# Node stage: the bias and the zero-sum row folded into the projection's 256 products, without separate bias products

### Which function is being tuned?

```python
xn = _layernorm(x, axis=-1)                  # (6250, 256): each row sums to 0
xt = jnp.matmul(x, weight).reshape(-1, heads, out_ch)        # graph attention, x is xn here
alpha_l = jnp.einsum('ehd,hd->eh', xt[row], attn_l)
alpha_r = jnp.einsum('ehd,hd->eh', xt[col], attn_r)
...
qkv = (x @ Wqkv.T + bqkv).reshape(B, N, 3, H, D)             # mixer, x is xn here
q, k, v = (qkv[0], qkv[1], qkv[2])
qn = _normalize(q) * (scale * temperature)
kn = _normalize(k) * scale
vN = v1 / N
kv_mod = jnp.einsum('bhni,bhnj,bhne->bhije', kn, kn, vN)     # second order sums over all nodes
kv = jnp.einsum('bhnd,bhne->bhde', kn, vN)
```

### What does the change do?

Each row of xn sums to zero, so the last channel is minus the sum of the others, and x @ W equals the sum over 255 channels of x times (W row minus last W row). The kernel now subtracts the last row of every weight from the others (DVE, before the first tile), writes only 255 columns of xn, keeps a 1.0 in the 256th, and puts the bias in the 256th row of the weights of q, k and v. For the graph weight that row becomes zero by the subtraction. The two bias products a tile, their operands and their preparation are gone. Loads: each of the three parts of the q, k, v weights is now three transfers in place of one, and four weight rows, broadcast over 128 partitions, take the place of the three broadcast biases.

```diff
--- before.py
+++ after.py
@@ -182,9 +182,7 @@
         w_hi = sb("w_hi", [128, 2, WC], F32R)
         w_lo = sb("w_lo", [128, 2, WC], F32R)
 
-        b_raw = q_full[:, 40:43, :].rearrange("p t d -> p (t d)")
-        b_two = sb("b_two", [128, 3 * D], F32R)
-        ones64 = sb("ones64", [128, PT], F32R)
+        w_last = q_full[:, 40:44, :].rearrange("p t d -> p (t d)")
         temp_p = sb("temp_p", [128, 3, G])
         eps_t = sb("eps_t", [PT, 1])
         FILLS_A, BI_A = 24, 4
@@ -280,11 +278,18 @@
                     sp.dma_start(x_all[:, t, :], x_v[:, t, :]).then_inc(s_x[t], 16)
                 wqkv = wqkvT.rearrange("(k p) n -> p k n", p=128)
                 sp.dma_start(w_raw[:, :, W_XT:W_XT + D], wg.rearrange("(k p) n -> p k n", p=128)).then_inc(s_w, 16)
-                sp.dma_start(w_raw[:, :, W_K:W_K + D], wqkv[:, :, D:2 * D]).then_inc(s_wk, 16)
+
+                def load(at, c0, done):
+
+                    sp.dma_start(w_raw[:, 0, at:at + D], wqkv[:, 0, c0:c0 + D]).then_inc(done, 16)
+                    sp.dma_start(w_raw[0:127, 1, at:at + D], wqkv[0:127, 1, c0:c0 + D]).then_inc(done, 16)
+                    sp.dma_start(w_raw[127:128, 1, at:at + D], bqkv[c0:c0 + D].partition_broadcast(1)).then_inc(done, 16)
+
+                load(W_K, D, s_wk)
                 sp.wait_ge(s_x[0], 16)
                 sp.dma_start(x_all[:, 2, :], x_v[:, 2, :]).then_inc(s_x[0], 16)
-                sp.dma_start(w_raw[:, :, 0:D], wqkv[:, :, 0:D]).then_inc(s_wqv, 16)
-                sp.dma_start(w_raw[:, :, D:2 * D], wqkv[:, :, 2 * D:3 * D]).then_inc(s_wqv, 16)
+                load(0, 0, s_wqv)
+                load(D, 2 * D, s_wqv)
                 for t in (3, 4, 5):
                     sp.wait_ge(s_x[t % 2], 16 * (t // 2))
                     sp.dma_start(x_all[:, t, :], x_v[:, t, :]).then_inc(s_x[t % 2], 16)
@@ -319,8 +324,12 @@
                 pool.memset(ss[:, :, 0:H, 1:2], (EPS / SCALE) ** 2).then_inc(s_init, 1)
                 pool.memset(ss[:, :, H:2 * H, 1:2], EPS ** 2).then_inc(s_init, 1)
                 pool.memset(kv[:, :, :, 0:1], 1.0).then_inc(s_init, 1)
-                for at, c0 in ((2 * D, D), (0, 0), (D, 2 * D)):
-                    pool.dma_start(b_raw[:, at:at + D], bqkv[c0:c0 + D].partition_broadcast(128)).then_inc(s_bias, 16)
+                pool.memset(xn[:, :, D - 1:D], 1.0).then_inc(s_init, 1)
+                wqkv = wqkvT.rearrange("(k p) n -> p k n", p=128)
+                pool.dma_start(w_last[:, W_XT:W_XT + D], wg[D - 1].partition_broadcast(128)).then_inc(s_bias, 16)
+                for at, c0 in ((3 * D, D), (0, 0), (D, 2 * D)):
+                    pool.dma_start(w_last[:, at:at + D], wqkvT[D - 1, c0:c0 + D].partition_broadcast(128)
+                                   ).then_inc(s_bias, 16)
                 for n, a in enumerate((src, dst)):
                     pool.dma_start(idx_raw[:, n, :], a.rearrange("(t p) -> t p", p=PT)).then_inc(s_ild, 16)
                 pool.wait_ge(s_temp, 16 * H)
@@ -349,7 +358,7 @@
                 act.dma_start(cst[:], consts).then_inc(s_cst, 16)
                 for n, a in enumerate((attn_r, attn_l)):
                     act.dma_start(attn[:, n, :], a.partition_broadcast(128)).then_inc(s_w, 16)
-                act.wait_ge(s_init, 6)
+                act.wait_ge(s_init, 7)
                 act.activation(norm[:, 0, 0:1], eps_t[:], ACT.Sqrt).then_inc(s_init, 1)
 
                 def step(t, u, div):
@@ -366,7 +375,7 @@
                     if inside(t + 2, TILES):
                         act.wait_ge(s_nmr, t + 3)
                         wait(act, s_tp, t + 1)
-                        act.activation(xn[:, u, :], x_all[:, t + 2, :], ACT.Identity, bias=nmr[:, u:u + 1],
+                        act.activation(xn[:, u, 0:D - 1], x_all[:, t + 2, 0:D - 1], ACT.Identity, bias=nmr[:, u:u + 1],
                                        scale=rstd[:, u:u + 1]).then_inc(s_xn, 1)
                     if inside(t, TILES):
                         act.wait_ge(s_qvmm, t + 1)
@@ -399,14 +408,11 @@
                                        p_t[u][:, 0:2 * PT], ACT.Copy).then_inc(s_hi, 1)
                 step(-3, 1, lambda d, n: (d - 3) // n)
                 step(-2, 0, lambda d, n: (d - 2) // n)
-                act.wait_ge(s_wk, 16)
+                act.wait_ge(s_prep, 7)
                 act.activation(w_hi[:, :, W_K:W_K + D], w_raw[:, :, W_K:W_K + D], ACT.Copy).then_inc(s_whi, 1)
                 step(-1, 1, lambda d, n: (d - 1) // n)
-                act.wait_ge(s_prep, 5)
                 act.activation(attn_cols(w_hi), attn_cols(w_raw), ACT.Copy).then_inc(s_whi, 1)
-                act.wait_ge(s_bias, 48)
-                act.activation(b_two[:], b_raw, ACT.Copy).then_inc(s_whi, 1)
-                act.wait_ge(s_wqv, 32)
+                act.wait_ge(s_prep, 9)
                 act.activation(w_hi[:, :, 0:2 * D], w_raw[:, :, 0:2 * D], ACT.Copy).then_inc(s_whi, 1)
                 act.activation(w_hi[:, :, W_XT:W_XT + D], w_raw[:, :, W_XT:W_XT + D], ACT.Copy).then_inc(s_whi, 1)
                 run(act, 0, TILES, step)
@@ -422,19 +428,13 @@
             @block.tensor
             def _(pe):
                 pe.wait_ge(s_cst, 16)
-                pe.wait_ge(s_init, 6)
-
-                def project(to, u, c0, n, done, bias=None):
+                pe.wait_ge(s_init, 8)
+
+                def project(to, u, c0, n, done):
 
                     passes = [(xT, w, k) for k in range(2) for xT, w in ((xT_hi, w_hi), (xT_hi, w_lo), (xT_lo, w_hi))]
                     for i, (xT, w, k) in enumerate(passes):
                         last = i == len(passes) - 1
-                        if last and bias:
-                            at, width, first = bias
-                            if first:
-                                pe.wait_ge(s_whi, 3)
-                                pe.wait_ge(s_prep, 8)
-                            pe.matmul(to[:, 0:width], ones64[:], b_two[:, at:at + width], start=False, stop=False)
                         mm = pe.matmul(to, xT[:, u, k, :], w[:, k, c0:c0 + n], start=i == 0, stop=last)
                     mm.then_inc(done, 1)
 
@@ -469,17 +469,17 @@
                         wait(pe, s_kk, KK * (t - 1))
                         if first:
                             pe.wait_ge(s_whi, 2)
-                            pe.wait_ge(s_prep, 7)
-                        project(p_k[u][0:PT, 0:D + GH], u, W_K, D + GH, s_kmm, (2 * D, D, first))
+                            pe.wait_ge(s_prep, 11)
+                        project(p_k[u][0:PT, 0:D + GH], u, W_K, D + GH, s_kmm)
+                        if first:
+                            pe.wait_ge(s_whi, 3)
+                            pe.wait_ge(s_prep, 12)
+                        wait(pe, s_qc, t)
+                        wait(pe, s_v, t)
+                        project(p_qv[0:PT, :], u, 0, 2 * D, s_qvmm)
                         if first:
                             pe.wait_ge(s_whi, 4)
-                            pe.wait_ge(s_prep, 9)
-                        wait(pe, s_qc, t)
-                        wait(pe, s_v, t)
-                        project(p_qv[0:PT, :], u, 0, 2 * D, s_qvmm, (0, 2 * D, False))
-                        if first:
-                            pe.wait_ge(s_whi, 5)
-                            pe.wait_ge(s_prep, 10)
+                            pe.wait_ge(s_prep, 13)
                         project(p_t[u][0:PT, XT0:XT0 + TW], u, W_XT, TW, s_xtmm)
                         if first:
                             turn_idx()
@@ -577,17 +577,24 @@
                 step(-4, 0, lambda d, n: (d - 4) // n)
                 step(-3, 1, lambda d, n: (d - 3) // n)
                 step(-2, 0, lambda d, n: (d - 2) // n)
-                dve.wait_ge(s_cst, 16)
-                dve.tensor_scalar(ones64[:], cst[:, 0:PT], 0.0, 1.0 / 64, ALU.mult, ALU.add).then_inc(s_prep, 1)
                 dve.wait_ge(s_w, 48)
+                dve.wait_ge(s_bias, 64)
+                xt_w = w_raw[:, :, W_XT:W_XT + D]
+                dve.tensor_tensor(xt_w, xt_w, w_last[:, W_XT:W_XT + D].unsqueeze(1).to_broadcast([128, 2, D]),
+                                  ALU.subtract).then_inc(s_prep, 1)
                 for a in range(2):
                     aw = attn[:, a, :].unsqueeze(1).to_broadcast([128, 2, D])
                     c = (W_R, W_L)[a]
                     dve.wait_ge(s_prep, 1 + 2 * a)
-                    dve.tensor_tensor(attn_w, w_raw[:, :, W_XT:W_XT + D], aw, ALU.mult).then_inc(s_prep, 1)
+                    dve.tensor_tensor(attn_w, xt_w, aw, ALU.mult).then_inc(s_prep, 1)
                     dve.wait_ge(s_prep, 2 + 2 * a)
                     dve.tensor_reduce(w_raw[:, :, c:c + GH], attn_w.rearrange("p k (h d) -> p k h d", h=GH), AX_X,
                                       ALU.add).then_inc(s_prep, 1)
+                for at, last, width, done, n in ((W_K, 3 * D, D, s_wk, 48), (0, 0, 2 * D, s_wqv, 96)):
+                    dve.wait_ge(done, n)
```

(10 more changed lines are left out.)

### What did one profiled run look like?

The page is one execution under the profiler, slowest core; times in us unless marked ns, Lnnn a source line. Parts: engine busy times, 40 slices in busy tenths (PEclk is TensorE's granted clock), DMA queues, the critical chain, the costliest instruction groups (busy, mean ns, idle before and its releaser), DMA issues. The chain is left out here.

```text
span 1230.9 us, 29597 instructions
## 1 busy us (share of the span) xinstructions
PE 1106.4 (90%) x9709; PEld 883.6 (72%) x9709; DVE 966.6 (79%) x2218; ACT 733.9 (60%) x1713; POOL 678.5 (55%) x663
## 2 busy tenths in 40 slices
PE   5999999999499999989999899627999999999992
PEld 4776776776377767666676677517999998998992
DVE  5999999999479898889989997734766776876863
ACT  4566565565387566656666666314666666666662
POOL 4888888888376677676776767430032231232233
PEclk8999999999699999999999999957999999999997
DMA  3222222221411111111111114113132332332200
GB/s 114 79 75 73 76 76 73 76 71 40 58 32 36 37 43 44 36 43 42 43 43 39 40 42 123 44 45 122 46 87 65 94 96 66 95 95 73 68 16 16
DMA packets 70324, 76.37 MB, mean 62 GB/s; under 512 B 29998, under 2 KB 59439, under 8 KB 70134
## 3 DMA queue, kind: packets, MB, share of 16 engines
q1 hardware_dynamic: 42784, 55.50, 15.1%
q0 software_dynamic: 26896, 19.11, 6.6%
q10 hardware_dynamic: 576, 0.90, 0.3%
HBM read 42.22 MB, written 35.80 MB: 63 GB/s over the span
## 5 line engine op out<-in xcount | busy, mean ns | idle before, releaser
L867 ACT ACTIVATE sq<-p_sel 128x500 f32<-128x500 f32 (+1 forms) x425 | 225.6, 578 | 84.4 <-PE p_sel L946 83.0
L1342 POOL DMA_INDIRECT out<-res,token x64 | 98.6, 1540 | 305.5 <-DVE res L1515 271.3
L334 POOL TENSOR_TENSOR feat<-qk_ext 125x544 f32<-125x544 f32 x150 | 178.8, 1222 | 7.2 <-ACT qk_ext L364 6.7
L946 PE MATMUL p_sel<-q_hlT,sel 128*128 128x250 f32 x800 | 176.1, 323 | 5.6 <-ACT sq L867 5.5
L1460 DVE TENSOR_TENSOR h_lo<-h,h_hi 128x492 fp32r<-128x492 f32 x128 | 84.9, 667 | 99.1 <-ACT h_hi L1368 98.6
L946 PEld LDWEIGHTS p_sel<-q_hlT,sel 128*128 128x128 f32 x800 | 122.7, 193 | 48.9 <-ACT sq L867 31.8
L1439 PE MATMUL p_o<-w_hi,h_hi 128*123 128x256 f32 x512 | 146.0, 285 | 0.9 <-DVE h_lo L1460 0.8
L1439 PE MATMUL p_o<-w_hi,h_lo 128*123 128x256 f32 x512 | 143.8, 281 | 0.0
L1439 PE MATMUL p_o<-w_lo,h_hi 128*123 128x256 f32 x512 | 143.7, 281 | 0.0
L1364 ACT ACTIVATE h<-p_h,b_now 128x492 f32<-128x492 f32 x128 | 85.1, 665 | 76.8 <-PE p_h L1416 69.5
L534 DVE TENSOR_TENSOR feat<-p_k,qk_ext 125x2176 f32<-125x2176 f32 x50 | 121.2, 2424 | 9.0 <-issue 6.9
(11 more groups left out here) (220 smaller groups left out, 2935.6 us busy)
## 6 DMA issues: line engine op xcount, KB each, us to landing
q_all<-in_w SPq DMA_DIRECT2D x16, 1024.0 KB, 9.7
slots<-blank SPq DMA_DIRECT2D x24, 334.4 KB
slot_rows<-slots SPq DMA_DIRECT2D x16, 501.6 KB
table<-t_st SPq DMA_DIRECT2D x50, 127.0 KB
x_all<-in_x SPq DMA_DIRECT2D x50, 125.0 KB
out<-row SPq DMA_DIRECT2D x25, 250.0 KB
out<-res,token POOLq DMA_INDIRECT x64, 5.2
q_all<-in_b SPq DMA_DIRECT2D x1, 984.0 KB
```

Source lines behind the costliest of these rows:

```text
L334: pool.tensor_tensor(products(u, h, h + 1), held_k(u, h, h + 1), shifted_k(u, h, h + 1), ALU.mult).then_inc(s_kkp, 1)
L867: act.activation(o, p_sel[k % 3][:, 0:n], ACT.Square).then_inc(s_sqd, 1)
L946: mm = pe.matmul(bank[:, c * NP:(c + 1) * NP], sel[:, (head % 2) * CH + ch, :], q_hlT[:, p, head // 2, :], start=True, stop=True)
L1342: pool.indirect_dma_start(out, bass.IndirectOffsetOnAxis(ap=token[:, (2 * p + b - 2) % 4, i:i + 1], axis=0), res[:, b, i, :], None, bounds ...
```

### How fast was the old version?

| | before |
|---|---|
| time, median of 3 runs | 1233.45 us (1227.94 to 1236.71) |
| the profiled execution's own time | 1232.67 us |
| span of the profile | 1230.9 us |
| granted clock of PE, mean | 0.959 |
| busy in the whole span | PE 90%, PEld 72%, DVE 79%, ACT 60%, POOL 55% |
| busy us in the 20 us from 20 to 40 | PE 19.38, DVE 17.49, ACT 11.65, POOL 16.15 |
| busy us in the 60 us from 160 to 220 | PE 60.00, DVE 54.73, ACT 36.20, POOL 49.77 |
| the same from 280 to 340 | PE 42.93, DVE 40.90, ACT 28.82, POOL 36.49 |

### Did it help?

Change in run time: +0.77%.

| | before | after |
|---|---|---|
| time, median of 10 runs each | 1231.86 us (1227.94 to 1236.71) | 1241.21 us (1240.38 to 1243.71) |
| ratio to before | | 1.0077, 95% interval 1.0060 to 1.0094 |
| span of the profile, granted clock | 1230.9 us, 0.959 | 1239.6 us, 0.959 |
| DVE's first product of line 534 (2176 columns) starts at | 20.93 us | 34.20 us |
| DVE starts on the finished sums, the end of the node stage | 311.47 us | 325.87 us |

The kernel became 9.35 us slower, 0.8%, just outside the forecast range. The pace of the loop of the node stage did not change. These are the lines of the kernel after that answer to the earlier trace rows: two of the timeline of DVE (start us, us, engine, line, operation, idle before), then waits from 100 to 330 us (total, times, longest), the one of PE for the kernel before as well.

The account below looks back on a forecast made before the run. DVE, not PE, was taken to set the pace of the node stage's loop. Loop 0, end of the stage -1.5 us, start +2 us: about +0.5 us, so 1234 us, range 1224 to 1241 in 8 cases of 10.

Parts of the forecast that it names:

- The account of the loop: Node stage loop: DVE sets the pace at 11.61 us for two tiles, so the 40 loop tiles give nothing.
- the start-up: Start of the node stage: added subtractions and loads, less what is saved there, together cost +2 us.
- the longer list of loads: Start of the node stage: more small weight loads may cost up to 1 us.
- the 0.36 us a tile of removed PE work: Node stage, PE: bias products into p_qv (0.24 us) and p_k (about 0.12 us), 18 us in 50 tiles.
- The two waits at the end of the stage: Last tiles of the node stage: two DVE waits ended by ScalarE, and so PE's projection, go, -1.5 us.
- Five subtractions and the rest of the preparation: Before the first tile, DVE: PE's first projection, waiting for w_lo until 18.12, starts some 2 to 3 us later.
- two products less on that tile: First tile of the node stage, PE at a lower clock: the missing bias products give back about 0.6 us.
- the terms given for it, 2.9 less 1.1 us: DVE at the start: five subtractions cost about 2.9 us; a constant and the bias split go, about 1.1 us.
- The strongest way to the other side: Node stage: PE and DVE coupled through buffers two deep, nearly all 0.36 us a tile return; faster by over 1%: chance 0.10.

### Why was the prediction wrong?

The forecast was 1234 us with a range of 1224 to 1241, some 0.5 us over the kernel before; measured was 1241.21 us, against 1231.86 us before. The account of the loop was right. The step that failed is a term of the start-up: the longer list of loads was given up to 1 us and cost 10.9 us of the kernel's time, more than the whole slowdown. That the time came out so near the range, and within the 1% that had most of the chance, is no merit of the forecast, as the cause was not in it.

**The main cause: three weight loads of 127 rows.** To leave the last row free for the bias, the new kernel loads the second half of the k, q and v weights as 127 rows of 1 KB in place of 128. While such a load is under way (13 to 18 us), the trace shows 24 GB/s and the hardware queue on 6.9% of 16 DMA engines, about one engine; the old kernel moved 267 GB/s from 6 to 11 us. SyncE's issue behind each of them, the instruction that starts the next transfer, took 6.23, 5.50 and 4.89 us in place of some 0.3 to 0.8. The next node tile arrived at 16.62 us in place of 12.12, the q and v weights were complete only at 28.34 us (ScalarE split them at 16.87 in the old kernel), and DVE's first long product started at 34.20 us in place of 20.93. The Trainium skill, page DMA: Bandwidth & Descriptors, section "Why a DMA increments its semaphore by 16 and not by 1", states a rule for this: a transfer is spread over the largest number of engines up to 16 that divides the slowest dimension of both its sides that is not of size 1, so 128 partitions go to 16 engines and 127 to one. The trace agrees, with its 1.1 engines.

The runs show it from both sides. With the 127 rows cut into 112 and 15, and otherwise only the counts waited for adapted, the new kernel took 1230.27 us, against 1232.06 for the old kernel run beside it (ratio to before 0.9988, interval 0.9970 to 1.0007), and the first product started at 23.46 us. With each of the old kernel's three weight loads cut into 128, 127 and 1 rows, and otherwise only such counts adapted, it took 1244.39 us against 1232.06 (ratio 1.0094, interval 1.0062 to 1.0127), and the first product started at 32.90 us. The single bias row is not to blame, though its issue is the one that looks long: with these rows issued by ScalarE, all three took 1.15 us together, SyncE was held at the next transfer instead (4.78 us at a node tile, 5.51 us at weights of 128 rows), and the time was 1243.06 us. Nor are the added subtractions: the new kernel with the loads cut into 112 and 15 has all of them, the old kernel with 127 rows has none.

Point by point:

- *DVE sets the pace of the loop, so the 0.36 us a tile of removed PE work are worth nothing there.* Right as far as PE goes. The period of two tiles was 11.61 us before and 11.60 us after, and 11.61 us in the old kernel without the bias products. PE's waits for GpSimd in front of the sums rose from 1.6 to 11.4 us (9.7 us in the old kernel without the products). PE had been busy for 60.00 of 60 us, which looked like the limit and was not. That DVE, at 54.73 of 60, is the limit in its place is read from its waits in the tiles from 100 us on, in the old kernel: 6.0 us behind its own statistics, 5.6 us at the turns of its own loop, and only 1.5 us for another engine. No run shortened DVE's work.
- *The two waits at the end of the stage go, 1.5 us.* Right in kind, too large in size: 0.41 and 1.13 us became one of 0.30 us, but from DVE's long product of the 45th tile (277.08 us before, 291.87 after) to the end of the stage it took 34.4 us before and 34.0 after, 0.4 us less. With the bias products left out of the old kernel, and nothing else, the stage ended 0.8 us earlier and the kernel took 1229.66 us against 1232.06 (ratio 0.9976, interval 0.9958 to 0.9994). These 2.4 us are what the missing products are worth by themselves, against the 18 us that the products add up to.
- *Five subtractions and the rest of the preparation start PE's first projection 2 to 3 us later; two products less on that tile give back 0.6 us.* Somewhat low: the terms given for it, 2.9 less 1.1 us, add up to 1.8, and with the loads cut into 112 and 15 rows it started at 21.71 us in place of 18.12, 3.6 us later. DVE's first product was 2.5 us later (23.46 against 20.93 us), and 0.6 us of it were left at the end of the stage (312.10 against 311.47 us). Most of what came back did so in the first six tiles: from DVE's first long product to its seventh took 34.4 us in place of 36.0. The missing products are not all of that, as they alone, left out of the old kernel, brought it to 35.6. The granted clock of PE also differed there: 1.00 from 20 to 25 us, its upper level of 2.4 GHz, in the new kernel with its loads cut into 112 and 15, and 0.51, its lower level of 1.2 GHz, in the old kernel.
- *The longer list of small loads may cost up to 1 us.* This is the step that failed. It spoke of the loads as a list of small ones, without a row for their price, and left out the number of rows in each. Their shape cost 10.7 us at the first product (34.20 against 23.46 us). Three us more went behind it: from first product to stage end took 291.7 us, against 288.6 with the loads cut into 112 and 15. They lie before DVE's seventh long product (37.5 us behind the first one, against 34.4). One tile there took 7.69 us in place of 5.81 (51.79 to 59.48 us, against 40.42 to 46.23), after ScalarE had waited 3.13 us for a store of the node table on the same late queue. The granted clock of PE was lower as well, 0.68 from 33 to 38 us and 0.83 from 53 to 63, against 1.00 in the other kernel's first tiles (20 to 53 us); what that cost is not separated. In the old kernel with its loads alone cut, the stretch from first product to stage end took 291.5 us against its own 290.5. Together the stage ended 13.8 us later than with the loads cut into 112 and 15, and the whole kernel 10.9 us (1241.21 against 1230.27).
- *The strongest way to the other side, 1217 us if PE and DVE were coupled.* It did not happen; the old kernel without the bias products took 1229.66 us.

What stays open: the new kernel's stage ended 14.4 us later than before, but its span grew by only 8.7 us. From the end of the node stage to the end of the span, the three profiled kernels with the new arithmetic took 913.7 us (as changed), 916.3 (loads cut into 112 and 15) and 915.2 (rows issued by ScalarE), and those with the old arithmetic 919.4 and 919.6 us (loads cut into 128, 127 and 1), or 917.5 us without the bias products. Runs of one kernel differ by 3 to 9 us, so a single profile of each does not settle whether this is a gain of the change in later stages or chance, and no run was made for it. Nor did a run tell why one issue, that of 15 rows, took 2.52 us while the two others like it took 0.43, or why an issue is held at all. How much of the 10.7 us comes from held issues and how much from the slow data is not separated either: the q and v weights were complete 5.7 us after the last held issue was over (28.34 and 22.62 us).

### What carries over to other kernels?

Before taking one row off a tile to make room for something, look at what that does to the loads: cut the transfer so that the pieces still spread over many DMA engines (112 and 15 in place of 127). Loading the full 128 rows and overwriting the last is another way, not tried here. When an issue in the queue's timeline takes microseconds, suspect the transfer ahead of it and not the one that is shown as long. And an engine that is busy all the time does not set the pace unless others wait for it: here PE was busy for 60.00 of 60 us, and of DVE's waits in the tiles from 100 us on, 11.6 us were behind its own work and 1.5 us for another engine.

### What was not expected of the hardware?

- While a load of 127 rows of 1 KB was under way, the queue moved 24 GB/s on 6.9% of 16 engines; by that rate 127 KB take about 5.3 us, an estimate. With 112 and 15 rows in its place no weight issue took more than 2.52 us.
- The queue that issued such a transfer was held: the next issue on SyncE took 4.8 to 6.2 us whatever it moved (a row of 1 KB, a node tile of 125 KB, weights of 128 KB), while the single rows by themselves were issued in 0.25 us each behind the cut loads. Whether another engine's queue would be held at the same moment was not seen: ScalarE's three issues (2.14 to 3.29 us) lay ahead of the held issue (from 4.79 us).
